# One 1024-column max for both heads, band products in the weighing buffers, and a new order of TensorE and of the loads

### What does this kernel compute?

```python
# q, k, v: (8, 16, 1024, 16) from x @ in_proj_weight.T + in_proj_bias; q divided by sqrt(16)
scores = einsum('bhid,bhjd->bhij', q, k)
rel = clip(pos[None, :] - pos[:, None], -64, 64) + 64
bias = take_along_axis(einsum('bhid,rd->bhir', q, rel_pe), rel, axis=-1)
attn = softmax(scores + bias, axis=-1)
y = layernorm(x + merge_heads(attn @ v) @ out_w.T + out_b)
out = layernorm(y + gelu(y @ bw1.T + b1) @ bw2.T + b2)   # bw1, bw2: signs times a row mean
```

### What was edited?

The first-half looks of both heads stand in neighbouring banks and are read by one max of 128x1024. The band addition no longer starts from that max: both results go to a small tile, and one reduction for each group of four tiles combines them. Each look has a fixed bank, and the order of the two heads changes with the unit. The band products of both heads and two tiles go into a weighing buffer of two banks, in the second half of a step, three steps ahead, with one copy, one write and one to three reads where there were two of each. The query loads move from SyncE's queue to GpSimd's. The weighted sums run two key tiles behind in place of one, with 8 units of probabilities kept, and are stored by one transfer instead of four. The turned maxima come at units 8 and 12 in place of 3 and 11.

```diff
             LOOK_AHEAD = 24
-            BAND_AHEAD = 36
+            BAND_STEPS = 3
             BANDS_OUT = 4
+            PROBS = 8
+            LOWEST = -3.0e38
             RING = 3
             LOOPS = (G - 4) // SLOTS
             FIRST, LAST = 1, 1 + LOOPS * SLOTS
             VCOLS = NT * HG * VC
             LOADS = 2 * HG
+            READS = (2, 1, 1, 3)
...
-            band_out = sb("band_out", [P, BANDS_OUT, 2, 2 * P], F32)
-            probs = sb("probs", [P, 4, HG, 512], F32)
-            partial_max = sb("partial_max", [P, 2, HG], F32)
+            band = band_all[:, 2 * P:].rearrange("p (a m h e c) -> p a m h e c", a=SLOTS, m=NM, h=HG, e=2)
+            band_out = sb("band_out", [P, BANDS_OUT, HG, 2, 2 * P], F32)
+            probs = sb("probs", [P, PROBS, HG, 512], F32)
+            partial_max = sb("partial_max", [P, 2, HG, QT, 2], F32)
...
-            ring_ps = [ctx.enter_context(nc.psum_tensor(f"ring_ps{a}", [P, 512], F32)) for a in range(RING)]
+            ring_ps = ctx.enter_context(nc.psum_tensor("ring_ps", [P, RING, 512], F32))
...
-            TURN_AT = {3: 0, 11: 1}
+            TURN_AT = {8: 0, 12: 1}
...
+            def bands_at(step, m):
+
+                return m >= QT and 0 <= step + BAND_STEPS < G
...
+            def band_index(step, m):
+                return (step + BAND_STEPS) * NM + m - QT
...
+            LOOK_SLOTS = (((0, 1), (2, 0)), ((1, 2), (0, 2)))
...
+                        if looks_at(step, u):
+                            n = look_index(step, u)
+                            look_heads[n] = (1, 0) if (m + u) % 2 == 0 and u % 2 == 0 else (0, 1)
+                            slots = LOOK_SLOTS[m % 2][u % 2]
+                            for h in look_heads[n]:
+                                occupy(("look", HG * n + h), slots[h])
+                        if step >= 0:
+                            what = ("scores", step * UNITS + u)
+                            weigh_of[what], weigh_before[what] = weighs % 2, in_weigh[weighs % 2]
+                            in_weigh[weighs % 2] = what
+                        weighs += 1
+                    if bands_at(step, m):
+                        what = ("band", band_index(step, m))
+                        weigh_of[what], weigh_before[what] = weighs % 2, in_weigh[weighs % 2]
+                        in_weigh[weighs % 2] = what
+                    if m >= QT:
+                        weighs += 1
...
+                def write_bands(i, n):
+
+                    c, m = n // NM, n % NM
+                    sp.wait_ge(s_be, cnt(i, NM, n + 1))
+                    sp.dma_start(flat(band_scr, band_base(c, m), [[BAND_ROW, P], [P * BAND_ROW, HG * 2], [1, 2 * P]]),
+                                 band_out[:, n % BANDS_OUT].rearrange("p h e c -> p (h e) c")
+                                 ).then_inc(s_bw[n % BANDS_OUT], 16)
...
+                def read_bands(i, n):
+                    c, m = n // NM, n % NM
+                    sp.wait_ge(s_bw[n % BANDS_OUT], cnt(i, 16 * NM // BANDS_OUT, 16 * (n // BANDS_OUT + 1)))
...
-                    for h in range(HG):
-                        for g in range(2):
-                            r0 = (h * 2 + g) * 32
-                            sp.dma_start(o_heads[(i * SLOTS + c) * HG + h, :, g * 512:(g + 1) * 512],
-                                         weighted_s[r0:r0 + VC, c % 2]).then_inc(s_ho[c % 2], 16)
+                    rows = o_scr.rearrange("b h g r t -> (b h g r) t")
+                    sp.dma_start(rows[bass.ds((i * SLOTS + c) * P, P)], weighted_s[:, c % 2]).then_inc(s_ho[c % 2], 16)
...
-                    if u == 1 and 0 <= step and step + 3 < G:
-                        if step > 0:
-                            sp.wait_ge(s_sc, cnt(i, 2 * UNITS, step * 2 * UNITS))
-                        load_queries(sp, i, step + 3)
-                    if u == 2 and step > 0:
+                    m = u // 2
+                    if u == 5 and step > 0:
                         store_sums(i, step - 1)
-                    if u == 4 and turns_at(step, 3):
+                    if u == 9 and turns_at(step, 8):
                         load_minus_max(i, step, 0)
-                    if u == 12 and turns_at(step, 11):
+                    if u == 13 and turns_at(step, 12):
                         load_minus_max(i, step, 1)
-                    if bands_at(step, u):
-                        write_band(i, step, u)
-                    n = chunk_index(step, u) - 2
-                    if u % 2 == 0 and 0 <= n < G * CH:
-                        read_band(i, n)
-
-                for c in range(3):
-                    load_queries(sp, 0, c)
+                    if u == 0 and bands_at(step - 1, NT - 1):
+                        read_bands(i, band_index(step - 1, NT - 1))
+                    if u % 2 and bands_at(step, m):
+                        if bands_at(step, m - 1):
+                            read_bands(i, band_index(step, m - 1))
+                        write_bands(i, band_index(step, m))
...
+                    if 0 <= step and step + 3 < G:
+                        if step > 0:
+                            pool.wait_ge(s_sc, cnt(i, 2 * UNITS, step * 2 * UNITS))
+                        load_queries(pool, i, step + 3)
...
-                                         ring_ps[slot_of["band", n]][:].rearrange("p (a c) -> p a c", a=2),
-                                         ACT.Copy).then_inc(s_be, 1)
+                        act.wait_ge(s_bw[n % BANDS_OUT], cnt(i, 16 * NM // BANDS_OUT, 16 * (n // BANDS_OUT)))
+                    nc.scalar.activation(band_out[:, n % BANDS_OUT].rearrange("p h e c -> p h (e c)"),
+                                         weigh_ps[weigh_of["band", n]][:], ACT.Copy).then_inc(s_be, 1)
...
+                    g, e = tile // QT, tile % QT
+                    if half == 0:
+                        reads = 16 * READS[tile // 2]
+                        if tile % 2 == 0:
+                            dve.wait_ge(s_b[tile // 2], cnt(i, reads, (c + 1) * reads))
+                            dve.sem_inc(s_passed, 1)
+                        dve.wait_ge(s_look, cnt(i, HG * UNITS, HG * (n + 1)))
+                        first, second = slot_of["look", HG * n], slot_of["look", HG * n + 1]
+                        nc.vector.reduce_max(partial_max[:, g, :, e, 0], ring_ps[:, first:second + 1],
+                                             AX_X).then_inc(s_seen, HG)
+                        if li % NT == 0 and n > 0:
+                            row_maxima(i, n)
+                        return
                     for h in range(HG):
-                        src = ring_ps[slot_of["look", HG * n + h]]
-                        first = partial_max[:, tile % 2, h:h + 1]
                         dve.wait_ge(s_look, cnt(i, HG * UNITS, HG * n + h + 1))
-                        if half == 0:
-                            nc.vector.reduce_max(first, src[:], AX_X).then_inc(s_seen, 1)
-                            continue
-                        j = tile // 2 * HG + h
-                        reads = 16 * (2, 1, 1, 3)[tile // 2]
-                        dve.wait_ge(s_b[j], cnt(i, reads, (c + 1) * reads))
-                        dve.wait_ge(s_seen, cnt(i, HG * UNITS, HG * (n - 1) + h + 1))
                         dve.sem_inc(s_passed, 1)
-                        mine = band[:, c % SLOTS, tile, h]
+                        mine = band[:, c % SLOTS, tile // 2, h, tile % 2]
                         bias = flat(no_band, 0, [mine.ap[0], [mine.offset - no_band.offset, 2], [1, 2 * P]])
-                        both = src[:].rearrange("p (a c) -> p a c", a=2)
-                        nc.vector.tensor_tensor_reduce(
-                            out=both, in0=both, in1=bias, scale=1.0, scalar=first, op0=ALU.add, op1=ALU.max,
-                            accum_out=row_max[:, tile // QT, h, tile % QT:tile % QT + 1]).then_inc(s_seen, 1)
+                        both = ring_ps[:, slot_of["look", HG * n + h]].rearrange("p (a c) -> p a c", a=2)
+                        nc.vector.tensor_tensor_reduce(out=both, in0=both, in1=bias, scale=1.0, scalar=LOWEST,
+                                                       op0=ALU.add, op1=ALU.max, accum_out=partial_max[:, g, h, e, 1:2]
+                                                       ).then_inc(s_seen, 1)
+
+                def row_maxima(i, n):
+
+                    g = (n // NT - 1) % 2
+                    dve.wait_ge(s_seen, cnt(i, HG * UNITS, HG * n))
+                    nc.vector.tensor_reduce(row_max[:, g], partial_max[:, g], AX_X, ALU.max).then_inc(s_rm, 1)
...
+                def wait_for(i, reader):
+
+                    if reader:
+                        kind, n = reader
+                        if kind == "look":
+                            pe.wait_ge(s_seen, cnt(i, HG * UNITS, seen_count(n)))
+                        elif kind == "turn":
+                            pe.wait_ge(s_tc, cnt(i, 2, n + 1))
```

(145 more changed lines are left out.)

107 lines of the change are left out of this document (51 added, 56 removed).

### Where does the old version spend its time?

One profiled execution on the slowest core, in us unless ns is written; L12 is line 12 of the kernel. 1 busy time (PEld: TensorE's weight loads), 2 busy tenths in 40 slices (PEclk: granted clock), 3 DMA queues, 4 the chain that ended last, 5 costly groups with the idle time before them and its releaser, 6 DMA issues. The chain is left out here.

```text
span 3120.1 us, 52208 instructions
## 1 busy us (share of the span) xinstructions
PE 2605.2 (83%) x14642; PEld 1421.6 (46%) x14642; DVE 1810.8 (58%) x3828; ACT 1657.7 (53%) x2238; POOL 483.5 (15%) x861
## 2 busy tenths in 40 slices
PE   5993888888888888887888887889888878949997
PEld 3552444444443444343434343444343434438887
DVE  2542665655555656565656555655565556448886
ACT  3431455645454555555655555555555555726676
POOL 0001111101010101111101010111011111046664
PEclk8995798988788878898988888988898889979999
DMA  7986555545454545555545554545454545233331
GB/s 221 342 319 184 150 159 141 163 134 148 135 147 132 148 136 148 142 154 141 161 136 147 141 146 138 160 137 140 134 162 134 149 141 158 60 107 99 105 98 41
DMA packets 428403, 463.16 MB, mean 148 GB/s; under 512 B 86933, under 2 KB 390758, under 8 KB 428134
## 3 DMA queue, kind: packets, MB, share of 16 engines
q1 hardware_dynamic: 370934, 386.26, 42.3%
q0 software_dynamic: 44160, 64.62, 8.1%
q10 hardware_dynamic: 13040, 8.80, 1.0%
HBM read 244.73 MB, written 213.39 MB: 147 GB/s over the span
## 5 line engine op out<-in xcount | busy, mean ns | idle before, releaser
L788 ACT ACTIVATE probs<-weigh_ps 128x1024 f32<-128x1024 f32 x1024 | 1049.4, 1026 | 839.9 <-PE weigh_ps L928 835.8
L829 DVE CUSTOM_DVE_ANT_1 ring_ps<-ring_ps,band_all,partial_max 128x512 f32<-128x512 f32 x1008 | 726.7, 757 | 563.0 <-PE ring_ps L892 270.5
L892 PE MATMUL ring_ps<-keys,queries 48*128 48x512 f32 x2048 | 943.6, 518 | 74.2 <-DVE partial_max L819 53.9
L819 DVE TENSOR_REDUCE partial_max<-ring_ps 128x1 f32<-128x512 f32 x1024 | 659.2, 685 | 468.7 <-PE ring_ps L892 467.1
L928 PE MATMUL weigh_ps<-queries,keys 50*128 50x512 f32 (+3 forms) x2688 | 834.8, 420 | 0.0
L892 PEld LDWEIGHTS ring_ps<-keys,queries 48*128 48x128 f32 x2048 | 391.1, 207 | 551.2 <-issue 224.8
L945 PE MATMUL sum_ps<-probs,values 128*32 128x512 f32 x4096 | 636.4, 698 | 0.2 <-ACT probs L788 0.2
L880 PE MATMUL ring_ps<-rel_terms,queries 48*128 48x256 f32 x1024 | 242.3, 322 | 261.8 <-DVE row_max L829 233.0
L915 PE MATMUL weigh_ps<-ident,band_all 128*128 128x128 f32 x2048 | 416.3, 322 | 48.8 <-issue 48.8
L776 ACT ACTIVATE band_out<-ring_ps 128x512 f32<-128x512 f32 x512 | 303.1, 593 | 287.2 <-PE ring_ps L880 269.3
L915 PEld LDWEIGHTS weigh_ps<-ident,band_all 128*128 128x128 f32 x2048 | 244.3, 157 | 393.6 <-ACT probs L788 252.7
(11 more groups left out here) (107 smaller groups left out, 1559.9 us busy)
## 6 DMA issues: line engine op xcount, KB each, us to landing
band_scr<-band_out SPq DMA_DIRECT2D x512, 256.0 KB, 3.7
band_all<-band_scr SPq DMA_DIRECT2D x256, 256.0 KB, 3.6
band_all<-band_scr SPq DMA_DIRECT2D x256, 128.0 KB, 2.4
keys<-k_scr POOLq DMA_DIRECT2D x128, 240.0 KB, 8.7
k_scr<-k_parts SPq DMA_DIRECT2D x16, 1792.0 KB, 8.4
q_scr<-q_parts SPq DMA_DIRECT2D x16, 1024.0 KB, 6.3
queries<-q_scr SPq DMA_DIRECT2D x128, 128.0 KB
keys<-k_scr POOLq DMA_DIRECT2D x128, 120.0 KB, 3.5
```

What stands on the lines that cost most here:

```text
L788: nc.scalar.activation(probs[:, u % 4], weigh_ps[u % 2][:], ACT.Exp).then_inc(s_pr, 1)
L819: nc.vector.reduce_max(first, src[:], AX_X).then_inc(s_seen, 1)
L829: nc.vector.tensor_tensor_reduce(out=both, in0=both, in1=bias, scale=1.0, scalar=first, op0=ALU.add, op1=ALU.max, accum_out=row_max[:, til ...
L892: nc.tensor.matmul(dst[:], query_rows(c, h, ROWS, tile * P, (tile + 1) * P), key_rows(c, h, ROWS, c0, c0 + 512), start=True, stop=True, ti ...
```

### What were the times without the change?

| what | value |
|---|---|
| time, median of 3 runs | 3144.74 us (3119.3 to 3159.11) |
| profiled execution, its own time | 3121.76 us |
| its span | 3120.1 us |
| mean granted TensorE clock | 0.875 of full |
| TensorE busy | 2605.2 us (83%) |
| VectorE busy | 1810.8 us (58%) |
| ScalarE busy | 1657.7 us (53%) |
| GpSimd busy | 483.5 us (15%) |
| data moved | 463.16 MB, 148 GB/s |
| stalled band additions start at | 1496.64, 1531.06 and 1566.11 us, one in a step of attention |

### What happened to the run time?

Run time went down by 14.8%.

The changed kernel takes 2669.5 us (median of 4 runs, 2668.05 to 2678.14), beside 3132.02 us for the kernel before in the same runs: a ratio of 0.852, 95% interval 0.8451 to 0.859. It is faster, by 462.5 us; the profiled execution has a span of 2667.1 us.

A forecast was written before the change was run, and what follows sets the result against it. TensorE was taken to set the attention stage's pace at full clock, with stalls behind late bands on top. From 3,145 us, 230 for stalls and 160 for the clock came off: 2,755 us, range 2,620 to 2,990.

The forecast's parts named there:

- My term for the stalls: Attention stage: nearly all TensorE idling behind VectorE's waits for bands goes, 191 of 1,900 us, scaled to 230 us.
- the clock's term: Attention stage: mean clock 0.88 means 540 us at half speed; ending stalls is worth up to 270, taken as 160 us.
- the way to slower: Step starts: minus-max load queues behind crowded band traffic, old stalls stay; one more 4 us wait, about 3,390 us; slower 0.05.
- The sum: Whole kernel: 3,145 less 230 for stalls and 160 for the clock, giving 2,755 us.
- VectorE's saving: Attention stage: one 1024-column max, 0.69 to 1.37 us, replaces two taking 1.37; hidden, as VectorE does not set the end.

### Why was the prediction right, and where it erred?

**The main cause.** In the kernel before, some loads and stores on SyncE's queue run on one or two of the 16 DMA engines. The band transfers (the terms of the relative positions, written to HBM and read back skewed) stand behind them in that queue and come late, so that VectorE waits some 4 us in each step and TensorE behind it. Each step two query loads filled 32 rows from 16 rows read twice; with only this load cut into two of 16 rows, on the same queue, at the same place and with the same bytes, the kernel took 2755.96 us instead of 3113.06, a gain of 357 us beside the 462.5 of the whole change. With the four stores of 17 rows of weighted sums also made into one of 128 it took 2712.75. Moving the query loads to GpSimd's queue, as the change does, is another way to the same end: that edit alone gave 2712.8 us, and the changed kernel with those loads put back took 2929.74. While VectorE waited for a band before the change, the DMA engines were busy to a share of 0.06 and moved 23 GB/s, one packet at a time.

**The size of it, from rows.** An estimate: if each 128 KB query load uses two engines and each 34 KB store one, and all of them the same first one, that engine gets 2 x 64 and 4 x 34 KB, 264 KB, which at 20 to 23 GB/s is 12 to 13.5 us. The trace has the packets of these loads and stores under way from 1514.50 to 1529.22 us, 14.7 us, beside other transfers. The band write behind them was issued at 1517.71 us and took 12.6 us to land.

**The time.** I forecast 2,755 us, 2,620 to 2,990, and faster with a chance of 0.88. Measured are 2669.5 us. Right was what bounded the stage: a wait of VectorE of some 4 us in each step, for a band not yet in, and the half clock behind it. My term for the stalls was 230 us. In the whole kernel before, TensorE waited 233 us for that addition, and its idle time fell by 231.4 us. That the two agree so closely is in part luck: its waits for the maxima rose from 53.9 to 121.4 us, while others fell.

**The step that failed: the clock's term.** For the slower products at the low clock I took 160 us, out of at most 270. TensorE's busy time fell by 221.6 us for the same 14,642 products, while the granted clock in the attention stage rose from 0.88 to 0.98. I discounted the bound with no row to say that the clock would stay low: in the windows that I had read, 1500 to 1588 us, it was low only behind a stall of TensorE.

**The length of the stage was misread.** I took 35 us for each of 64 steps, 2,240 us, and put down everything above 1,700 us (512 pairs of units at 3.3 us) to the stall. A step before took 38.2 us in the mean, some 2,440 us in all; 191 us of 1,900 scaled to that is 246 us and not 230, and the bound on the clock's term is about 290 and not 270. Nor was the rest all stall: with the query loads moved to GpSimd's queue and nothing else, most steps take 30.1 us, 3.8 us a pair (one in four, with the jump of the loop, takes longer). The pair that I read was lighter than the mean one. The sum did not use the 1,700 us, so this did no harm to the forecast. The 3,390 us of the way to slower is off as well: 64 waits of 4 us on top of 3,145 are 3,401.

**The reason was right in part.** I put the late bands down to the lead and to the queue that they share with query loads and stores. The lead is the lesser part: 40 units instead of 36 gave 2935.2 us alone, and nothing on top of the moved loads (2711.18 against 2712.8). The queue is a true part of it: on GpSimd's queue the same loads left TensorE 1.5 us of waits for band additions in 1,600 us, and on ScalarE's 31.7 in 1,700, of 191 in 1,900. What I missed is the form. Loads on SyncE's queue as such do no such harm: with the 32-row ones cut in two, at the same place, the kernel was 357 us faster. I did not look at the shape of the transfers. The share of 0.06 during a wait for data was in the trace, and I had read only the mean of 0.53.

**VectorE's saving is hidden, as forecast.** The one max of 1226 ns in place of two of 685 made no difference: with it split again, the changed kernel took 2665.77 us, beside 2669.5. It gives the change its name, and none of its gain.

**The way to slower did not come.** I feared that the band traffic, crowded into half a step, would hold up the load of the turned maxima. TensorE waited 9.3 us in all for that load in the whole kernel.

**What stays open.** The moved loads alone give 2712.8 us and the changed kernel 2669.5. Some 43 us lie between the two, and the other parts remain for them: order of TensorE, ring, merged transfers and copies, and the one store of sums in place of four, which was worth 43 us where the query loads stay on SyncE's queue. By the traces of these two an ordinary step takes 29.7 us instead of 30.1, and one with the loop's jump, one in four, 33.8 instead of 35.7; the packets of one of the two instruction queues fell from 156 to 30. No run took these parts one by one. Nor do the runs show why the same loads, still two or four packets at a time on GpSimd's queue, hold up so little there.

### What carries over to other kernels?

When an engine waits for data, read the DMA's busy share in that stretch and not its mean: a share of one engine in 16 at 20 GB/s says that a transfer was split badly, not that bandwidth is short. Look at how many packets are under way at once. Give each load and store a partition count and a source whose outer dimension can be spread over all engines; cut one that reads rows twice, and pad one of 17 rows. A longer lead hides only part of such a hold-up (2935.2 us), and issuing the loads from a busy ScalarE turns it into another stall (3057.34 us).

A short stall of TensorE can cost about twice its length, as the clock falls behind it: in this change 231 us less of idle time came with 222 us less of slower products. That is no fixed rate. With four units more of lead the idle time fell by 145 us and the busy time by only 40, and with the loads on ScalarE's queue the idle time fell by 100 us while the busy time rose by 36.5. Stalls have to go, not only to get shorter.

### What did the runs show of the hardware that I had not expected?

- A badly split transfer delays what stands behind it: a 256 KB band write took 12.6 us to land instead of 3.7, and SyncE needed up to 7.97 us to issue one.
- GpSimd's queue, with over four times the packets for the queries (38,912 more there, 8,448 fewer on SyncE's), was the better place by 413.6 us. The rows of the queries are 6,144 packets of 4096 bytes on either queue; the rest are packets of 4 bytes. Its loads of the same shape land in 2.9 us in the median.
- The Trainium skill, "DMA: Bandwidth & Descriptors", section "Why a DMA increments its semaphore by 16 and not by 1", says that on GpSimd's path a split over few engines starts at an engine that moves on from transfer to transfer; no run here shows which engines were used.
- Behind a stall of 1.6 us, with two pauses of 0.3 us ahead of it, the granted clock stood at half for some 9 us, from 1530 to 1539, in the run with the loads on ScalarE's queue.
- An addition with a running maximum takes 695 ns for 128x512 in the changed kernel, where it starts from a constant, and 757 in the kernel before, where it starts from a value for each partition. That this is the reason is not shown, as the layout of the bands changed with it.
